# Transposing the updated rows of the early layers in fp32, with the split into two f16 halves moved behind the transpose

**Profile.** The page is one execution under the profiler, slowest core; times in us unless marked ns, Lnnn a source line. Parts: engine busy times, 40 slices in busy tenths (PEclk is TensorE's granted clock), DMA queues, the critical chain, the costliest instruction groups (busy, mean ns, idle before and its releaser), DMA issues. The chain is left out here.

```text
span 2949.7 us, 86195 instructions
## 1 busy us (share of the span) xinstructions
PE 2696.9 (91%) x27500; PEld 1815.7 (62%) x27500; DVE 2101.2 (71%) x5517; ACT 2092.3 (71%) x5577; POOL 1230.3 (42%) x1737
## 2 busy tenths in 40 slices
PE   1778787799999999999999999999999999999997
PEld 1444444366666666666666666666666666666663
DVE  5666676567777777777777777777777777777764
ACT  4545555377777777777777777777777777777772
POOL 4010101244444445555554554444445555555422
PEclk7889898899999999999999999999999999999998
DMA  5545555533333334433333434333334433333324
GB/s 181 185 148 181 181 182 190 208 119 126 123 117 120 129 127 151 146 122 127 118 127 121 161 119 158 118 118 124 125 117 160 146 126 123 120 129 117 119 87 139
DMA packets 116658, 408.20 MB, mean 138 GB/s; under 512 B 16338, under 2 KB 41234, under 8 KB 83090
## 3 DMA queue, kind: packets, MB, share of 16 engines
q0 software_dynamic: 38720, 273.17, 27.2%
q1 hardware_dynamic: 77906, 134.63, 13.9%
HBM read 352.17 MB, written 47.19 MB: 135 GB/s over the span
## 5 line engine op out<-in xcount | busy, mean ns | idle before, releaser
L1172 DVE SCALAR_TENSOR_TENSOR PH<-SS,st,PH 128x544 f16<-128x544 f32 x512 | 475.6, 929 | 1.2 <-ACT PH L1106 1.2
L1159 DVE COPY SS<-SN 128x32 f32<-128x32 f32 x512 | 177.0, 346 | 391.9 <-PE bank L100 371.2
L1106 ACT ACTIVATE PH<-SS,st 128x544 f16<-128x544 f32 x512 | 382.5, 747 | 74.4 <-DVE st L1168 68.4
L98 PE MATMUL bank<-PT,KV 128*128 128x128 f16 x2048 | 370.2, 220 | 33.9 <-ACT PT L1113 33.9
L1064 ACT ACTIVATE SS<-SS,st 128x544 f32<-128x544 f32 x512 | 388.5, 759 | 0.1
L1160 DVE CUSTOM_DVE_ANT_0 SS<-bank,MK,mnew 128x512 f32<-128x512 f32 x512 | 380.8, 744 | 0.3 <-issue 0.3
L99 PE MATMUL bank<-PT,KV 128*128 128x128 f16 x2048 | 369.5, 219 | 0.0
L100 PE MATMUL bank<-PT,KV 128*128 128x128 f16 x2048 | 369.5, 219 | 0.0
L1319 PEld LDWEIGHTS bank<-ident,PH 128*128 128x128 f16 x4096 | 293.2, 98 | 123.4 <-DVE PH L1172 3.1
L1112 ACT ACTIVATE PT<-bank 128x512 f32<-128x512 f32 x512 | 302.9, 592 | 78.7 <-PE bank L1320 78.5
L1319 PE MATMUL bank<-ident,PH 128*128 128x128 f16 x4096 | 341.3, 219 | 2.1 <-DVE PH L1172 2.1
(11 more groups left out here) (279 smaller groups left out, 7600.3 us busy)
## 6 DMA issues: line engine op xcount, KB each, us to landing
bg_raw<-in_bulk SPq DMA_DIRECT2D x75, 512.0 KB, 4.2
w_split<-bg_split SPq DMA_DIRECT2D x80, 256.0 KB
W<-w_split SPq DMA_DIRECT2D x40, 512.0 KB, 6.0
kv_split<-bg_split SPq DMA_DIRECT2D x128, 128.0 KB
VN<-VH SPq DMA_DIRECT2D x256, 32.0 KB, 1.8
YT<-in_x SPq DMA_DIRECT2D x5, 1024.0 KB, 6.3
x_rows<-X SPq DMA_DIRECT2D x4, 1024.0 KB, 4.3
KV<-kv_split,ic POOLq DMA_INDIRECT x256, 5.9
```

The source lines that it names most:

```text
L98: pe.matmul(psum, left(0), right(0), start=first, stop=False, skip_group_check=True)
L1106: act.activation(PH[:, j % 2, 0, :], SS[:, j % 2, :], ACT.Copy, scale=st[:, j % 2, 4:5]).then_inc(s["ph_hi"], 1)
L1172: dve.scalar_tensor_tensor(PH[:, j % 2, 1, :], SS[:, j % 2, :], st[:, j % 2, 4:5], PH[:, j % 2, 0, :], ALU.mult, ALU.subtract).then_inc(s[ ...
```

**Starting point.**

- profiled execution, device time: 2951.49 us
- its span: 2949.7 us
- TensorE matmul busy: 2696.9 us (91%)
- TensorE weight load busy: 1815.7 us (62%)
- VectorE busy: 2101.2 us (71%)
- ScalarE busy: 2092.3 us (71%)
- mean granted TensorE clock: 0.972
- store of a group's rows `x_rows<-X`, 1024 KB, issue to landing: 4.3 us

**Computes.**

```python
x = x + L0_ffn(L0_cond(x))      # token mixing by condition, then routed low-rank products
x = x + L1_ffn(L1_cond(x))      # x @ W.T + bias + low-rank part; permuted per-head gelu FFN
x = x + L2_ffn(L2_cond(x))      # token mixing, then x @ W.T + low-rank part with softmax weights
x = x + L3_ffn(L3_cond(x))      # paged attention over 512 cached keys, then a linear layer
```

**Patch.** At both turns TensorE transposes X itself in fp32 (four transposes of 128x128 a block against eight of f16). ScalarE then writes the high half and VectorE the low half straight from the PSUM bank, each for all four blocks. The split of X ahead of the turn goes away; `split_x` remains for the two token mixings, so the counts of its semaphores change with it.

```diff
 # ScalarE, mid-group
                     bulk_hi(1)
-                    split_x(1)
+                    for u in range(U):
+                        act.wait_ge(s["xt_mm"], g * 2 * U + u + 1)
+                        act.activation(XT[:, 0, :, u * P:(u + 1) * P], banks[u][:, :].rearrange("p (c t) -> p c t", t=P),
+                                       ACT.Copy).then_inc(s["xt_hi"], 1)
                     bulk_hi(2)
-                    for u in (0, 2):
-                        act.wait_ge(s["xt_mm"], g * 2 * U + u + 1)
-                        act.activation(XT[:, :, :, u * P:(u + 1) * P].rearrange("p h c t -> p (h c) t").bitcast(F32),
-                                       halves[u].rearrange("p (n t) -> p n t", t=P).bitcast(F32), ACT.Copy).then_inc(s["xt_act"], 1)
 # ScalarE, end of the group
                     low_rows(1)
-                    split_x(3)
-                    for u in (0, 2):
+                    for u in range(U):
                         act.wait_ge(s["xt_mm"], g * 2 * U + U + u + 1)
-                        act.activation(res["x3T"][:, :, :, ds(g * GT + u * P, P)].rearrange("p h c t -> p (h c) t"),
-                                       halves[1 + u].rearrange("p (n t) -> p n t", t=P), ACT.Copy).then_inc(s["xt_act"], 1)
+                        act.activation(res["x3T"][:, 0, :, ds(g * GT + u * P, P)], banks[1 + u][:, :].rearrange("p (c t) -> p c t", t=P),
+                                       ACT.Copy).then_inc(s["xt_hi"], 1)
 # VectorE, mid-group
                     bulk_lo(1)
-                    split_x(1)
-                    for u in (1, 3):
-                        dve.wait_ge(s["xt_mm"], g * 2 * U + u + 1)
-                        dve.tensor_copy(XT[:, :, :, u * P:(u + 1) * P].rearrange("p h c t -> p (h c) t").bitcast(F32),
-                                        halves[u].rearrange("p (n t) -> p n t", t=P).bitcast(F32)).then_inc(s["xt_dve"], 1)
+                    for u in range(U):
+                        dve.wait_ge(s["xt_hi"], g * 2 * U + u + 1)
+                        dve.tensor_tensor(XT[:, 1, :, u * P:(u + 1) * P], banks[u][:, :].rearrange("p (c t) -> p c t", t=P),
+                                          XT[:, 0, :, u * P:(u + 1) * P], ALU.subtract).then_inc(s["xt_lo"], 1)
 # VectorE, end of the group
-                    split_x(3)
-                    for u in (1, 3):
-                        dve.wait_ge(s["xt_mm"], g * 2 * U + U + u + 1)
-                        dve.tensor_copy(res["x3T"][:, :, :, ds(g * GT + u * P, P)].rearrange("p h c t -> p (h c) t"),
-                                        halves[1 + u].rearrange("p (n t) -> p n t", t=P)).then_inc(s["xt_dve"], 1)
-
-                    dve.wait_ge(s["xt_act"], g * 4 + 4)
-                    dve.wait_ge(s["xt_dve"], g * 4 + 4)
+                    for u in range(U):
+                        dve.wait_ge(s["xt_hi"], g * 2 * U + U + u + 1)
+                        dve.tensor_tensor(res["x3T"][:, 1, :, ds(g * GT + u * P, P)], banks[1 + u][:, :].rearrange("p (c t) -> p c t", t=P),
+                                          res["x3T"][:, 0, :, ds(g * GT + u * P, P)], ALU.subtract).then_inc(s["xt_lo"], 1)
+
+                    dve.wait_ge(s["xt_lo"], g * 2 * U + 2 * U)
                     dve.memset(tick[:, 0:1], 0.0).then_inc(s["group_done"], 1)
 # TensorE
                     def turn_x(k, bank0):
                         for u in range(U):
-                            pe.wait_ge(s["xh_lo"], g * 4 * U + (2 * k + 1) * U + u + 1)
-                            for h in range(2):
-                                for c in range(KC):
-                                    last = pe.transpose(halves[bank0 + u][:, (h * KC + c) * P:(h * KC + c + 1) * P],
-                                                        XH[:, h, u, c * P:(c + 1) * P], res["ident"][:, :])
+                            pe.wait_ge(s["x_up"], g * 12 + 2 * k * U + u + 1)
+                            for c in range(KC):
+                                last = pe.transpose(banks[bank0 + u][:, c * P:(c + 1) * P], X[:, u, c * P:(c + 1) * P], res["identf"][:, :])
                             last.then_inc(s["xt_mm"], 1)
...
                     turn_x(0, 0)
-                    pe.wait_ge(s["xt_act"], g * 4 + 2)
-                    pe.wait_ge(s["xt_dve"], g * 4 + 2)
+                    pe.wait_ge(s["xt_lo"], g * 2 * U + U)
```

More of the change, by code:

```diff
@@ L384, in early_layers @@
         names = ("x_in group_done xh_hi xh_lo ut_mm ut_hi ut_lo ll_mm ll_ev sm_step sm_exp lp lh_hi lh_lo lt_mm "
-                 "lt_ev o_mm x_up xt_mm xt_act xt_dve alt_in ic_in bg_in h_mm hf ht_hi ht_lo y_mm yf yt_hi yt_lo "
+                 "lt_ev o_mm x_up xt_mm xt_hi xt_lo alt_in ic_in bg_in h_mm hf ht_hi ht_lo y_mm yf yt_hi yt_lo "
                  "up_mm gelu gh_hi gh_hi_odd gh_lo dn_mm tt_hi tt_lo op_mm xb qk_mm qs pr sc hh_mm hh o2_mm x_out "
@@ L472, in split_x @@
                             if k > 0:
-                                act.wait_ge(s["x_up"], g * 12 + (k - 1) * U + u + 1)
+                                act.wait_ge(s["x_up"], g * 12 + U + u + 1)
                             act.activation(XH[:, 0, u, :], (X if k else XN)[:, u, :], ACT.Copy).then_inc(s["xh_hi"], 1)
@@ L529, in _ @@
                     act.activation(TT[:, 0, KC - 1, :], banks[6 + (KC - 1) % 2][:, :], ACT.Copy).then_inc(s["tt_hi"], 1)
-                    split_x(2)
+                    split_x(1)
                     mixed(1)
@@ L560, in split_x @@
                         for u in range(U):
-                            dve.wait_ge(s["xh_hi"], g * 4 * U + k * U + u + 1)
+                            dve.wait_ge(s["xh_hi"], g * 2 * U + k * U + u + 1)
                             dve.tensor_tensor(XH[:, 1, u, :], (X if k else XN)[:, u, :], XH[:, 0, u, :], ALU.subtract).then_inc(s["xh_lo"], 1)
@@ L661, in _ @@
                     softmax(1, 1.0)
-                    dve.wait_ge(s["xh_lo"], g * 4 * U + 3 * U)
+                    dve.wait_ge(s["xh_lo"], g * 2 * U + 2 * U)
                     dve.tensor_tensor(X[:, :, :], X[:, :, :], w["b2"][:, :].unsqueeze(1).to_broadcast([P, U, D]), ALU.add).then_inc(s["xb"], 1)
@@ L684, in mix @@
                         for u in range(U):
-                            pe.wait_ge(s["xh_lo"], g * 4 * U + 2 * k * U + u + 1)
+                            pe.wait_ge(s["xh_lo"], g * 2 * U + k * U + u + 1)
                             for c in range(KC):
```

**Predicted.** At two turns in each of four early groups, TensorE waits for a chain over VectorE, ScalarE and itself. Mid-turns some 1.5 us plus end-turns 3 us: 4 to 5 us off 2959, so 2954 us, 2946 to 2961 in eight of ten cases.

**Outcome.** The kernel needs nearly the same time, 0.28% less.

The changed kernel took 2949.54 us (median of seven runs, 2947.43 to 2955.83) against 2959.24 us before in the same comparison: ratio 0.9972, interval 0.9962 to 0.9983. In a second comparison, on the chip of experiment 3, it took 2944.52 us against 2956.38 us, ratio 0.9966 (0.9955 to 0.9978). So it is faster, by 8 to 12 us, as the ratios or the medians are taken. The forecast was 2954 us.

A forecast was written before the change was run, and what follows sets the result against it.

The forecast's parts named there:

- the chain: Mid-turn: transposes directly follow the updates, four subtractions follow the background pass; next products at 462.5 instead of 464.80, 2 us earlier.
- its slower side: Clock low for longer, products slow 5 us and more, PSUM reads by both engines 1 us a turn: 2964 us; slower: 0.06.
- the clock behind the mid-turn: Products behind the mid-turn run at half clock after TensorE's idle wait, losing 1.75 us; net gain 0.3 to 0.5 us a group.
- The prediction's other case: Early layers, both turns: if the clock doesn't fall, the gain is 4 x 2 + 3 = 11 us, giving 2948 us.
- what the end-turn is worth: Turn at each group's end: transposes under the updates, then subtractions paced by ScalarE; about 1 us each for three groups, 3 us.

The follow-up runs named there:

- experiment 3: The changed kernel with one more VectorE memset (1.3 us) between the background pass and the four subtractions of the mid-turn; 2958.4 us against 2944.52 for the changed kernel.

**Why the prediction was right in direction and too small.**

**The main cause.** The gain comes from the turn in mid-group (the mid-turn). With it alone changed the kernel took 2939.65 us against 2953.53 us (ratio 0.9952, 0.9938 to 0.9966), and the last group took 119.46 us, as with both turns changed (119.42), against 122.88 before. The updated rows reach the next products in 3.66 us in place of 6.31, in every group. VectorE still does four subtractions behind its background pass, as long as before (2.48 us against 2.49). What is gone is what stood behind them, the rest of the f16 transposes and the copies out of PSUM: the fp32 transposes run ahead of the subtractions, under the background pass, and the products begin 0.13 us after the last subtraction in place of 2.77. In the kernel before with its clock held up there, the same path took 5.20 us; so 1.1 of the 2.65 us are the half clock in the old turn, and 1.5 us the shorter chain.

**The terms do not add up.** In the last group the updates end 0.62 us later after the group's start than before, the turn is 2.65 us shorter, and what follows is 1.43 us shorter, 0.9 of it at the end-turn: 3.46 us in all. Such a sum tells where the time went in one trace, not what each term is worth. Over all eight profiles the second to fourth group took on average either 119.5 us (the four with the new mid-turn) or 122.9 to 123.1 us (the kernel before with and without the attention's gathers, the kernel before with the clock held up, and the changed kernel with 1.34 us of memset added in the mid-turn), and nothing between. With a mid-turn of 5.20 us and the clock up behind it a group took 123.1 us, with one of 5.21 us and half clock behind it 122.9. Why a group's time falls near one of these two is not shown.

**Right: the chain.** The prediction let the transposes follow the updates directly and the four subtractions follow the background pass. The trace shows this; the subtractions took 0.62 us each, not 0.69, and the turn became 2.65 us shorter, not 2. No cost of both engines reading PSUM, which the prediction set at 1 us a turn for its slower side, shows in them. Sixteen fp32 transposes took 1.91 us at full clock, 32 of f16 3.55 us, nearly all at half clock.

**Wrong: the clock behind the mid-turn.** The prediction took 1.75 us a group off, because TensorE would stand idle for about 3.5 us and the products would then run at half clock. That is the step that failed. The transposes ended 1.0 us after the updates in place of 0.6, TensorE was idle for 2.65 us, and the granted clock stayed at 1.00. The mechanism itself is real: with 1.34 us of memset added ahead of the subtractions, so that TensorE was idle for 4.19 us, the clock fell to 0.50 as the products began, VectorE's pass behind the products came 3.43 us later in place of 1.34, and the kernel took 2958.4 us against 2944.52. The prediction's other case, 11 us if the clock holds, had the clock right, and 9.7 and 11.9 us were measured; but that its size fits is luck. It was four times 2 us at the mid-turn and 3 us at the end-turn. Measured were 3.4 us and more a group, 14.2 us over the early layers, none of it from the end-turn in the last three groups, and the attention then took part of it back.

**Wrong: what the end-turn is worth.** The forecast was 1 us in each of three groups. The end of a group does come 0.9 us sooner after the updates (3.16 us against 4.06). But the transposes now end sooner as well, TensorE waits 5.12 us for the next group's first work in place of 3.94, the clock falls earlier, and 0.75 us are gone by the next mid-turn: its products begin 25.66 us after the group's start, against 24.91 with the old end-turn. In a group's time (119.42 against 119.46 us) nothing is left.

**Not a clock gain.** In the kernel before, 40 added transposes without use kept the clock at 1.00 through the mid-turn. The turn's transposes shrank from 3.55 to 2.43 us, and the kernel took 2953.61 us against 2953.53: the slow stretch moved to a later place in the group, where the mean clock fell from 0.95 to 0.93.

**Not foreseen: the attention.** The early layers end 14.2 us earlier in the first profile, and the span is 2.1 us shorter. The attention's 61 rounds took 8.7 us longer there, as other VectorE passes met two-input passes of GpSimd (a 0.18 us copy took 1.54 us). In a second profile of the same kernel they took 8.1 us less. It is a spread of single executions nearly as large as the gain. How often each pattern comes was not measured, so what part of the gain it takes from a median stays open; with the attention's gathers left out, when nearly all rounds are alike, the medians of the two kernels were 10.35 us apart, with a spread of 7 to 9 us in each.

**What to carry to other kernels.**

Where rows must be both split and transposed, transposing them whole and splitting on the way out of PSUM leaves nothing behind the split, neither transposes nor copies; look for what already runs ahead of the last step (here a background pass) to hide the transposes. When work is taken out of a wait of TensorE, read whether that wait ends before or after the granted clock falls: the same idle microsecond can cost itself alone or, as here, twice as much and more. Do not expect a saved microsecond to come out whole in the period of a repeated stage: here 0.9 us at the end-turn and 1.1 us of clock at the mid-turn left no trace in it. When a small gain is sought, compare a repeated stage's period in several traces before reading the difference of two spans.

**What the runs showed that was not expected.**

An idle time of TensorE of 2.52 us ahead of the mid-turn let the clock fall in the kernel before (0.62 in the stretch 460 to 461 us), and one of 2.65 us did not in the changed one. So near 2.5 us the length of the wait alone doesn't tell.

A VectorE copy of 128x32 elements between buffers takes 0.18 us, and up to 1.07 us when it begins beside a two-input pass of GpSimd, 1.54 us when it begins at the end of a gather's issue with such a pass behind it. What holds it in the last 0.2 us of that issue is not shown. The Trainium skill, "SBUF — State Buffer", section "SBUF: two separate sides", says that VectorE, for passes in a two-port mode or with two inputs in SBUF, and GpSimd share one pair of ports as an exclusive lock, and that the one that comes second waits. The traces agree: the 120 copies over 0.4 us in 61 rounds of the kernel before last until a GpSimd pass has ended, and 0.04 to 0.05 us more. Of the rounds' length, 35.60 us with gathers and 35.33 us without, 0.27 us goes with the gathers. Two patterns of such meetings can each keep up for dozens of rounds, one of 35.60 us and one of mostly 35.65 to 35.83 us, and the same kernel showed both.
